# Transposes of xn and of the probabilities by DMA instead of TensorE, in a layernorm, attention and ternary FFN kernel

## The chip, the cores and the metric

The kernel runs on one core of a Trainium2 chip. A core has TensorE (PE in the profile) for matmuls, VectorE (DVE), ScalarE (ACT) and GpSimd (POOL) for work on tiles, SyncE (SP), which here only issues DMAs, and 16 DMA engines that all queues share. Each engine runs its own instruction stream in order and meets the others through semaphores. The metric is the device time of one execution in microseconds, lower is better.

## The reference

x is [4, 512, 512] in float32. For each of the four batches of 512 rows:

```python
xn = _layernorm(x, axis=-1)
q, k, v = split(xn @ Wqkv + bqkv)                 # 128 columns each
attn = softmax(q @ k.T / sqrt(128)) @ v
s = attn @ Wo + bo
gate_w, up_w, down_w = ternary weights * per-row scales     # FF = 1792
hidden = silu(xn @ gate_w.T) * (xn @ up_w.T)
g = silu(hidden @ down_w.T)
out = x + s * g
```

## The kernel before

A batch is four row tiles of 128 rows (index t) and, once transposed, four column chunks of 128 (index j). Matmul inputs are float16, and a float32 value is carried as two of them: a hi part, which is the value rounded, and a lo part, which is the difference. That is why each operand appears as xn_hi and xn_lo, pt_hi and pt_lo, hid_hi and hid_lo, and why products come in pairs or threes.

The order of work is written out by hand for each engine, in one loop over the batches. TensorE's backbone are the 14 FFN chunks (gate_chunk, 16 matmuls of 128x512 each, alternating PSUM banks, so that chunk c waits for VectorE to be done with chunk c-2), then down_group (140 pairs of matmuls in 5 pieces). The attention of batch b and the preparation of batch b+1 are put between chunks: scores after chunk 0; the transposes of the probabilities (transpose_probs, L780) after chunk 2; probabilities times v after chunk 3; the output projection after chunk 4; the transposes of the next batch's xn (transpose_xn, L721) after chunk 5; its projections to q and k (L733, L740) after chunk 6 and to v after chunk 7. A transpose on TensorE is a matmul with an identity; it takes float32 and lands in PSUM, from where ScalarE copies it out (xnT at L334, pt_hi at L366) and VectorE and GpSimd make the hi and lo parts (L520, L283, L547).

For each FFN chunk ScalarE computes a tanh (gate_tanh, L387), VectorE two products (L564 and L570, the second gives hidden), ScalarE hid_hi (L392) and GpSimd hid_lo (L299). The layernorm runs on VectorE ahead of its use: for batch 1 in batch 0's chunks 2 to 4 (layernorm_stats, _variance, _newton, _apply), for batch b+2 in chunks 9 to 12 of batch b. x has one buffer, x_sb, which is reloaded once TensorE has transposed it (xt_full). At the end of a batch finish_group combines the down projection, the attention and x, and SP stores it.

SP's queue, in order: x of batch 0, the attention weights, x of batch 1, two rows of constants, and then per batch the second copy of x (x_out), x of batch b+2, and the five stores.

Of the kernel before, what the change touches and what calls it, by code (L numbers as in the profile page):

```python
# [5 lines left out]
ALU = mybir.AluOpType  # L6
# [18 lines left out]
def gated_attention_ffn(nc, x, wqkv, bqkv, wo, bo, gate_t, up_t, down_t, gate_s, up_s, down_s, out):  # L25
# [20 lines left out]
    with ExitStack() as ctx:  # L46
# [43 lines left out]
        x_sb = sb("x_sb", [P, TT, H], F32)  # L90
        x_out = sb("x_out", [P, TT, H], F32)
        xnT = sb("xnT", [P, HC, S], F32)
# [21 lines left out]
        inv_sum = sb("inv_sum", [P, TT], F32)  # L114
        probs = sb("probs", [P, TT, S], F32)
        pt_sb = sb("pt_sb", [P, 2, TT, S], F16)
# [17 lines left out]
        pt_bank = side_bank  # L134
# [11 lines left out]
        x_loaded = [sem(f"x_loaded{t}") for t in range(TT)]  # L146
# [25 lines left out]
        xn_made = sem("xn_made")  # L172
        xt_full = sem("xt_full")
# [16 lines left out]
        probs_made = sem("probs_made")  # L190
        pt_full = sem("pt_full")
        pt_hi_made = sem("pt_hi_made")
        pt_lo_made = sem("pt_lo_made")
# [32 lines left out]
        def _(sp):  # L226
            def load_x(b, t):
                sp.dma_start(x_sb[:, t, :], x_tiles[b, t]).then_inc(x_loaded[t], 16)

            def reload_x(b):  # L230
                sp.wait_ge(xt_full, b * HC)
                for t in range(TT):
                    load_x(b, t)
# [12 lines left out]
            for t in range(TT):  # L246
                load_x(0, t)
# [4 lines left out]
            reload_x(1)  # L252
            sp.dma_start(bo_row[:], bo.to_broadcast([P, H])).then_inc(rows_loaded, 16)
            sp.dma_start(half_down_s[:], down_s.to_broadcast([P, H])).then_inc(rows_loaded, 16)
            for b in range(B):
# [8 lines left out]
        def _(pool):  # L264
# [15 lines left out]
            def take_xn_lo(b):  # L280
                for j in range(HC):
                    pool.wait_ge(xhi_made, b * HC + (j + 1))
                    nc.gpsimd.tensor_tensor(xn_lo[:, b % 2, j, :], xnT[:, j, :], xn_hi[:, b % 2, j, :],  # L283
                                            ALU.subtract).then_inc(xlo_made, 1)

# [16 lines left out]
            pool.wait_ge(x_loaded[TT - 1], 16)  # L302
            for k in range(2):
                load_gate_up(k)
            take_xn_lo(0)
# [4 lines left out]
            for b in range(B):  # L310
                for c in range(FC):
                    take_hidden_lo(b, c)
                    if b == 0 and c < 3:
                        load_gate_up(c + 4)
                    if b == 0 and 3 <= c < 3 + B:
                        load_down(c - 3)
                    if c == 4:
                        add_bo(b)
                    if b + 1 < B:
                        if c == 5:  # L320
                            take_xn_lo(b + 1)
                        if c == 6:
                            take_qkv_lo(b + 1, range(0, 2))
                        if c == 7:
                            take_qkv_lo(b + 1, range(2, 3))

        @block.scalar
        def _(act):
            def evacuate_xt(b, chunks=range(HC)):
                for j in chunks:  # L330
                    act.wait_ge(xt_full, b * HC + (j + 1))
                    if j == 0 and b >= 1:
                        act.wait_ge(xlo_made, b * HC)
# [19 lines left out]
            def exponentials(b, tiles):  # L353
                for t in tiles:
                    act.wait_ge(negmax_made, b * TT + (t + 1))
                    if t == 0 and b >= 1:
                        act.wait_ge(mixed_made, b * PC)
                    nc.scalar.activation(probs[:, t, :], row_bank(t), ACT.Exp, bias=neg_max[:, t:t + 1],
                                         scale=score_scale[:], accum_out=row_sum[:, t:t + 1]).then_inc(exp_made, 1)

            def take_pt_hi(b):
                for j in range(TT):
                    act.wait_ge(pt_full, b * TT + (j + 1))
                    if j == 0 and b >= 1:
                        act.wait_ge(out_made, b * PC)
                    nc.scalar.activation(pt_hi[:, j, :], pt_bank(j), ACT.Copy).then_inc(pt_hi_made, 1)  # L366
# [53 lines left out]
            evacuate_xt(0, range(0, 2))  # L420
            act.wait_ge(norm_step, NORM_STEPS)
            for n in range(3):
                if n == 1:
                    evacuate_xt(0, range(2, HC))
# [11 lines left out]
            for b in range(B):  # L436
                gate_tanh(b, 0)
                take_hidden_hi(b, 0)
                exponentials(b, range(0, 3))
                gate_tanh(b, 1)  # L440
                exponentials(b, range(3, TT))
                take_hidden_hi(b, 1)
                gate_tanh(b, 2)
                take_hidden_hi(b, 2)
                take_pt_hi(b)
                gate_tanh(b, 3)
                take_hidden_hi(b, 3)
                evacuate_o(b)
                gate_tanh(b, 4)
                take_hidden_hi(b, 4)  # L450
                evacuate_attn(b)
                gate_tanh(b, 5)
                take_hidden_hi(b, 5)
                if b + 1 < B:
                    evacuate_xt(b + 1)
                gate_tanh(b, 6)
                take_hidden_hi(b, 6)
                if b + 1 < B:
                    evacuate_q(b + 1)
                    evacuate_k(b + 1)  # L460
                gate_tanh(b, 7)
                take_hidden_hi(b, 7)
                if b + 1 < B:
                    evacuate_v(b + 1)
                for c in range(8, FC):
                    gate_tanh(b, c)
                    take_hidden_hi(b, c)
                finish_group(b)

        @block.vector  # L470
        def _(dve):
            def layernorm_stats(b):
                for t in range(TT):
                    dve.wait_ge(x_loaded[t], (b + 1) * 16)
                    last = nc.vector.bn_stats(stats[:, t, :], x_sb[:, t, :])
# [34 lines left out]
            def layernorm_apply(b):  # L510
# [405 lines left out]
```

## Time and profile before

| | |
|---|---|
| time, median of 3 runs | 399.67 us (397.21 to 399.7) |
| the profiled execution | 398.89 us |
| its span, first to last instruction | 396.8 us |
| mean granted TensorE clock | 0.985 |
| busy: PE, DVE, ACT, POOL | 382.2, 232.1, 134.4, 125.3 us |
| HBM traffic over the span | 63 GB/s |

A busy share is an average over stages with different limits, so TensorE's 96% says that it is the engine to follow, not where it loses time. That is read from the chain that ended last and from the timelines, below. A granted clock of 1.0 is 2.4 GHz, 0.5 is 1.2 GHz.

### The profile page before, as it was taken

Reading aid. Unit: us, or ns where it says so; the run is one execution under the profiler, and the core shown is the slowest. Engines: PE = TensorE matmul, PEld = TensorE weight load, DVE = VectorE, ACT = ScalarE, POOL = GpSimd, SP = SyncE. Lnnn points to the kernel's source line nnn. Section 1 sums busy time; section 2 is a strip of 40 time slices with the busy share of each in tenths; the row PEclk is TensorE's granted clock in tenths of the full one; section 3 lists DMA queues with packets and bytes.
Section 4 is the critical chain, followed back from the end, with each engine's and each line's share of the span. In section 5 each row is a group of like instructions: output and inputs, shape, how many; then the busy total and the mean of one; then the engine's idle time right before and its main releaser. Section 6 shows DMA issues by size and latency. Waiting matters only on the chain.

```text
span 396.8 us, 5221 instructions
## 1 busy us (share of the span) xinstructions
PE 382.2 (96%) x2078; PEld 202.2 (51%) x2078; DVE 232.1 (59%) x436; ACT 134.4 (34%) x235; POOL 125.3 (32%) x117
## 2 busy tenths in 40 slices
PE   8699967999999999999999999999999999999995
PEld 8355525454447455464447454554445554444445
DVE  5958798339546854638745774634425775434335
ACT  3425523233112544433311554333301364333101
POOL 4565455633200224733300124742310122533100
PEclk9899996999999999999999999999999999999999
DMA  8994866900011300300001400000000400000011
GB/s 228 220 241 57 106 61 88 145 2 0 0 55 40 121 0 0 107 0 2 0 27 55 132 2 0 2 0 2 0 26 29 149 11 0 0 2 0 0 55 53
DMA packets 23543, 20.00 MB, mean 50 GB/s; under 512 B 8800, under 2 KB 17504, under 8 KB 23520
## 3 DMA queue, kind: packets, MB, share of 16 engines
q0 software_dynamic: 14624, 5.51, 12.0%
q1 hardware_dynamic: 8464, 14.16, 10.8%
q8 instruction: 16, 0.26, 0.3%
q10 hardware_dynamic: 432, 0.02, 0.1%
q14 instruction: 7, 0.06, 0.0%
HBM read 20.99 MB, written 4.19 MB: 63 GB/s over the span
## 4 chain that ended last, share of the span: by engine, by line
PE 93%; DVE 3%; issue 2%; DMA 1%; ACT 0%; SPq 0%; DVEq 0%
PE psum L713 54%; PE psum L840 24%; PE psum L733 4%; PE psum L721 2%; PE psum L780 2%; PE psum L740 2%; DMA x_sb<-in_x 1%; PE psum L808 1%; PE psum L805 1%; PE psum L791 1%; PE psum L790 1%; PE psum L806 1%; PE psum L795 1%; DVE xn_hi L520 1%; DVE x_sb L514 0%
## 5 line engine op out<-in xcount | busy, mean ns | idle before, releaser
L299 POOL TENSOR_TENSOR hid_lo<-hidden,hid_hi 128x512 f16<-128x512 f32 x56 | 65.2, 1165 | 222.9 <-ACT hid_hi L392 222.9
L840 PE MATMUL psum<-down_w,hid_hi 128*128 128x512 f16 (+1 forms) x280 | 88.3, 337 | 0.0
L840 PE MATMUL psum<-down_w,hid_lo 128*128 128x512 f16 (+1 forms) x280 | 88.1, 336 | 0.0
L713 PE MATMUL psum<-xn_hi,gate_w 128*128 128x512 f16 x224 | 85.6, 382 | 0.0
L713 PE MATMUL psum<-xn_lo,gate_w 128*128 128x512 f16 x224 | 85.4, 381 | 0.0
L713 PE MATMUL psum<-xn_hi,up_w 128*128 128x512 f16 x224 | 84.9, 379 | 0.0
L713 PE MATMUL psum<-xn_lo,up_w 128*128 128x512 f16 x224 | 84.9, 379 | 0.0
L392 ACT ACTIVATE hid_hi<-hidden 128x512 f16<-128x512 f32 x56 | 35.3, 630 | 118.2 <-DVE hidden L570 118.2
L564 DVE SCALAR_TENSOR_TENSOR gate_act<-gate_act,psum 128x512 f32<-128x512 f32 x56 | 38.3, 684 | 43.6 <-ACT gate_act L387 43.4
L570 DVE SCALAR_TENSOR_TENSOR hidden<-gate_act,hid_scale,psum 128x512 f32<-128x512 f32 x56 | 41.8, 747 | 15.2 <-PE psum L713 14.2
L387 ACT ACTIVATE gate_act<-psum,tanh_scale 128x512 f32<-128x512 f32 x56 | 38.4, 686 | 26.7 <-PE psum L713 26.0
L579 DVE TENSOR_TENSOR probs<-psum,half_down_s 128x512 f32<-128x512 f32 (+1 forms) x20 | 11.7, 584 | 48.5 <-PE psum L840 48.1
L397 ACT ACTIVATE probs<-probs 128x512 f32<-128x512 f32 (+1 forms) x20 | 10.9, 546 | 81.2 <-DVE probs L579 81.2
L840 PEld LDWEIGHTS psum<-down_w,hid_lo 128*128 128x128 f16 x280 | 27.4, 98 | 21.5
L840 PEld LDWEIGHTS psum<-down_w,hid_hi 128*128 128x128 f16 x280 | 27.4, 98 | 21.5
L713 PEld LDWEIGHTS psum<-xn_hi,up_w 128*128 128x128 f16 x224 | 21.9, 98 | 26.5
L713 PEld LDWEIGHTS psum<-xn_lo,up_w 128*128 128x128 f16 x224 | 21.9, 98 | 26.4
L713 PEld LDWEIGHTS psum<-xn_hi,gate_w 128*128 128x128 f16 x224 | 22.1, 99 | 25.3 <-issue 0.8
L713 PEld LDWEIGHTS psum<-xn_lo,gate_w 128*128 128x128 f16 x224 | 22.1, 98 | 25.3 <-issue 0.6
L283 POOL TENSOR_TENSOR xn_lo<-xnT,xn_hi 128x512 f16<-128x512 f32 x16 | 20.6, 1313 | 5.1 <-DVE xn_hi L520 5.1
L524 DVE CAST qkv_hi<-wqkv_sb 128x512 f16<-128x512 f32 x12 | 7.8, 652 | 22.6 <-ACT wqkv_sb L340 12.0
L289 POOL TENSOR_TENSOR qkv_lo<-wqkv_sb,qkv_hi 128x512 f16<-128x512 f32 x12 | 13.9, 1154 | 12.1 <-DVE qkv_hi L524 12.1
(114 smaller groups left out, 431.2 us busy)
## 6 DMA issues: line engine op xcount, KB each, us to landing
x_sb<-in_x SPq DMA_DIRECT2D x16, 256.0 KB, 3.9
x_out<-in_x SPq DMA_DIRECT2D x16, 256.0 KB, 3.7
out<-x_out SPq DMA_DIRECT2D x12, 256.0 KB, 2.0
gate_w<-in_gate_t POOLq DMA_DIRECT2D x7, 256.0 KB, 5.1
up_w<-in_up_t POOLq DMA_DIRECT2D x7, 256.0 KB, 5.5
down_w<-in_down_t POOLq DMA_DIRECT2D x4, 448.0 KB, 6.0
out<-x_out SPq DMA_DIRECT2D x8, 128.0 KB, 1.7
wqkv_sb<-in_wqkv SPq DMA_DIRECT2D x2, 384.0 KB, 5.1
```

The costliest lines, as they stand in the source:

```text
L283: nc.gpsimd.tensor_tensor(xn_lo[:, b % 2, j, :], xnT[:, j, :], xn_hi[:, b % 2, j, :], ALU.subtract).then_inc(xlo_made, 1)
L289: nc.gpsimd.tensor_tensor(qkv_lo[:, n, :], qkv_f32[:, n, :], qkv_hi[:, n, :], ALU.subtract).then_inc(qkv_lo_made, 1)
L299: nc.gpsimd.tensor_tensor(hid_lo[:, c, :], hidden[:, c % 2, :], hid_hi[:, c, :], ALU.subtract).then_inc(lo_made, 1)
L387: nc.scalar.activation(gate_act[:, c % 2, :], gate_bank(c), ACT.Tanh, scale=tanh_scale[:, c:c + 1]).then_inc(gtanh_made, 1)
L392: nc.scalar.activation(hid_hi[:, c, :], hidden[:, c % 2, :], ACT.Copy).then_inc(hi_made, 1)
L397: nc.scalar.activation(y_tanh[:, n % 2, lo:hi], half_y[:, n % 2, lo:hi], ACT.Tanh).then_inc(ytanh_made, 1)
L564: nc.vector.scalar_tensor_tensor(out=gate_act[:, c % 2, :], in0=gate_act[:, c % 2, :], scalar=1.0, in1=gate_bank(c), op0=ALU.add, op1=ALU. ...
L570: nc.vector.scalar_tensor_tensor(out=hidden[:, c % 2, :], in0=gate_act[:, c % 2, :], scalar=hid_scale[:, c:c + 1], in1=up_bank(c), op0=ALU ...
L579: nc.vector.tensor_tensor(half_y[:, n % 2, lo:hi], down_bank(n, lo, hi), half_down_s[:, lo:hi], ALU.mult).then_inc(halfy_made, 1)
L713: last = nc.tensor.matmul(out, stationary, moving, start=(n == 0), stop=(n == len(terms) - 1))
L733: nc.tensor.matmul(bank, w[:, j, cols], xn_hi[:, b % 2, j, :], start=(j == 0 and w is wqkv_hi), stop=False)
L840: last = nc.tensor.matmul(down_bank(n, lo, hi), half[:, c, bass.ts(t, P)], down_w[:, c, lo:hi], start=(c == 0 and half is hid_hi), stop=(c ...
```

## The change

Three transposes of xn (batches 1 to 3; batch 0's stays on TensorE) and the four of the probabilities leave TensorE. In their place the values are split into hi and lo while they still lie in rows, each row tile of 128x512 float16 is written to SBUF, and SP issues a transposing DMA per tile and part, SBUF to SBUF: 8 per batch for the probabilities and 8 for the next batch's xn, 56 in all. The hi parts (probs_hi, xn_rows_hi) are made by ScalarE. probs_lo is made by VectorE in one operation from the probabilities, a scale per row (probs_scale) and probs_hi; the separate normalization goes. xn_rows_lo is made by GpSimd.

x gets two buffers (x_both), so that x of batch 1 is loaded right after the attention weights, x of batch 2 after batch 0's transposes, and x of batch 3 in batch 1. xnT, now used only for batch 0, shares the buffer of attn.

The pieces between the chunks move: probabilities times v from after chunk 3 to after chunk 5, the output projection from 4 to 6, the projections to q and k from 6 to 7, that to v from 7 to 8. ScalarE's, VectorE's and GpSimd's parts move with them. The xn row parts for batch 1 are made in chunks 4 and 5 of batch 0, those for batch b+2 in chunk 12. The loads of down_w on GpSimd's queue start in chunk 5 instead of 3.

```diff
@@ SP @@
+            def turn_xn(b):
+                if b >= 2:
+                    sp.wait_ge(up_full, (b - 1) * FC)
+                for t in range(TT):
+                    cols = bass.ts(t, P)
+                    sp.wait_ge(xrows_hi_made, (b - 1) * TT + (t + 1))
+                    sp.dma_start_transpose(xn_hi[:, b % 2, :, cols], xn_rows_hi[:, t, :]).then_inc(xhi_turned[t], 16)
+                    sp.wait_ge(xrows_lo_made, (b - 1) * TT + (t + 1))
+                    sp.dma_start_transpose(xn_lo[:, b % 2, :, cols], xn_rows_lo[:, t, :]).then_inc(xlo_turned[t], 16)
...
             for b in range(B):
                 load_x_out(b)
-                if b + 2 < B:
-                    reload_x(b + 2)
+                turn_probs(b)
+                if b + 1 < B:
+                    turn_xn(b + 1)
+                if b == 1:
+                    load_x(3)
                 store_group(b)
@@ GpSimd @@
+            def take_rows_lo(b):
+                for t in range(TT):
+                    pool.wait_ge(xrows_hi_made, (b - 1) * TT + (t + 1))
+                    if b >= 2:
+                        pool.wait_ge(xlo_turned[t], (b - 1) * 16)
+                    nc.gpsimd.tensor_tensor(xn_rows_lo[:, t, :], x_sb(b)[:, t, :], xn_rows_hi[:, t, :],
+                                            ALU.subtract).then_inc(xrows_lo_made, 1)
@@ ScalarE @@
+            def take_rows_hi(b, tiles=range(TT)):
+                for t in tiles:
+                    act.wait_ge(xn_made, b * TT + (t + 1))
...
+                    nc.scalar.activation(xn_rows_hi[:, t, :], x_sb(b)[:, t, :], ACT.Copy).then_inc(xrows_hi_made, 1)
+            def take_probs_hi(b, t):
+                act.wait_ge(pscale_made, b * TT + (t + 1))
...
+                nc.scalar.activation(probs_hi[:, t, :], probs[:, t, :], ACT.Copy,
+                                     scale=probs_scale[:, t:t + 1]).then_inc(probs_hi_made, 1)
...
                     gate_tanh(b, c)
                     take_hidden_hi(b, c)
+                    if c == 12 and b + 2 < B:
+                        take_rows_hi(b + 2)
@@ VectorE @@
-            def normalize(b, t):
...
+            def take_probs_lo(b, t):
+                dve.wait_ge(pscale_made, b * TT + (t + 1))
+                dve.wait_ge(probs_hi_made, b * TT + (t + 1))
...
+                nc.vector.scalar_tensor_tensor(out=probs_lo[:, t, :], in0=probs[:, t, :],
+                                               scalar=probs_scale[:, t:t + 1], in1=probs_hi[:, t, :],
+                                               op0=ALU.mult, op1=ALU.subtract).then_inc(probs_lo_made, 1)
@@ TensorE @@
             for b in range(B):
                 gate_chunk(b, 0)
                 scores(b)
-                gate_chunk(b, 1)
-                gate_chunk(b, 2)
-                transpose_probs(b)
-                gate_chunk(b, 3)
+                for c in range(1, 6):
+                    gate_chunk(b, c)
                 probs_times_v(b)
-                gate_chunk(b, 4)
+                gate_chunk(b, 6)
                 project_o(b)
-                gate_chunk(b, 5)
+                gate_chunk(b, 7)
                 if b + 1 < B:
                     pe.wait_ge(attn_read, (b + 1) * HT)
                     pe.wait_ge(attn_done, (b + 1) * HT)
-                    transpose_xn(b + 1)
-                gate_chunk(b, 6)
-                if b + 1 < B:
                     project_qk(b + 1)
-                gate_chunk(b, 7)
+                gate_chunk(b, 8)
```

In the listings that follow a row is a line of the program, the operation, what it writes and reads, the shape, and how often it stands in a row.

VectorE in batch 0, from chunk 4 (gate_act and hidden are a chunk's two products). Before:

```order
L564 SCALAR_TENSOR_TENSOR gate_act<-gate_act,psum 128x512
L570 SCALAR_TENSOR_TENSOR hidden<-gate_act,hid_scale,psum 128x512
L514 TENSOR_SCALAR x_sb<-x_sb,mean,rstd 128x512 x4
L679 TENSOR_SCALAR half_down_s<-half_down_s,w_unscale 128x512
L559 SCALAR_TENSOR_TENSOR attn<-psum,attn_scale,bo_row 128x512 x2
L564 SCALAR_TENSOR_TENSOR gate_act<-gate_act,psum 128x512
L570 SCALAR_TENSOR_TENSOR hidden<-gate_act,hid_scale,psum 128x512
L520 CAST xn_hi<-xnT 128x512 x4
```

The same place now, from chunk 4:

```order
L629 SCALAR_TENSOR_TENSOR gate_act<-gate_act,psum 128x512
L635 SCALAR_TENSOR_TENSOR hidden<-gate_act,hid_scale,psum 128x512
L576 TENSOR_SCALAR x_both<-x_both,mean,rstd 128x512 x2
L629 SCALAR_TENSOR_TENSOR gate_act<-gate_act,psum 128x512
L635 SCALAR_TENSOR_TENSOR hidden<-gate_act,hid_scale,psum 128x512
L576 TENSOR_SCALAR x_both<-x_both,mean,rstd 128x512 x2
L617 CAST oT_hi<-wo_sb 128x512
L619 TENSOR_TENSOR oT_lo<-wo_sb,oT_hi 128x512
L629 SCALAR_TENSOR_TENSOR gate_act<-gate_act,psum 128x512
L635 SCALAR_TENSOR_TENSOR hidden<-gate_act,hid_scale,psum 128x512
L624 SCALAR_TENSOR_TENSOR attn<-psum,attn_scale,bo_row 128x512 x2
```

The apply is in two halves around chunk 5, the split of the attention's output (oT_hi, oT_lo), which stood after chunk 3, follows the second half, the last part of the attention (attn) follows chunk 6 instead of 4, and the casts of xn_hi are gone.

GpSimd, the row of hid_lo that spans the end of batch 0 (chunk 8 on) and the start of batch 1. Before:

```order
L289 TENSOR_TENSOR qkv_lo<-wqkv_sb,qkv_hi 128x512 x2
L299 TENSOR_TENSOR hid_lo<-hidden,hid_hi 128x512
L289 TENSOR_TENSOR qkv_lo<-wqkv_sb,qkv_hi 128x512
L299 TENSOR_TENSOR hid_lo<-hidden,hid_hi 128x512 x11
L295 TENSOR_TENSOR attn<-attn,bo_row 128x512 x2
```

And now (chunks 9 to 12 are the four, chunk 13 the first of the eight):

```order
L334 TENSOR_TENSOR qkv_lo<-wqkv_sb,qkv_hi 128x512
L344 TENSOR_TENSOR hid_lo<-hidden,hid_hi 128x512 x4
L328 TENSOR_TENSOR xn_rows_lo<-x_both,xn_rows_hi 128x512 x4
L344 TENSOR_TENSOR hid_lo<-hidden,hid_hi 128x512 x8
L340 TENSOR_TENSOR attn<-attn,bo_row 128x512 x2
```

Four differences for the batch after the next now stand between the hid_lo of chunk 12 and that of chunk 13.

SP's queue in batch 0, from the second copy of x on. Before:

```order
L239 DMA x_out<-in_x 128x512 x4
L228 DMA x_sb<-in_x 128x512 x4
L244 DMA out_0<-x_out 128x512 x3
L244 DMA out_0<-x_out 128x256 x2
L239 DMA x_out<-in_x 128x512 x4
```

And now, where the pair of the first two transposes stands four times for each of the two tensors (the last pair of the probabilities and the first of xn are shown):

```order
L265 DMA_TRANSPOSE pt_sb<-probs_hi 128x4x128
L267 DMA_TRANSPOSE pt_sb<-probs_lo 128x4x128
L254 DMA_TRANSPOSE xn_hi<-xn_rows_hi 128x4x128
L256 DMA_TRANSPOSE xn_lo<-xn_rows_lo 128x4x128
L254 DMA_TRANSPOSE xn_hi<-xn_rows_hi 128x4x128
```

Between the second copy of x and the stores of a batch there are now sixteen transposing DMAs in a row.

## Rows read from the trace of the kernel before

**Rows 1.** Page, part 1: busy us, share of the span, instructions.
```profile
PE 382.2 (96%) x2078; PEld 202.2 (51%) x2078; DVE 232.1 (59%) x436; ACT 134.4 (34%) x235; POOL 125.3 (32%) x117
```

**Rows 2.** Chain that ended last, in order of time: start us, us, what.
```profile
10.21 1.93 DVE x_sb L514 x4
...
38.97 1.75 PE psum L780 x16
...
56.26 5.80 issue
62.06 3.65 PE psum L721 x16
65.71 4.49 PE psum L713 x16
70.20 3.45 PE psum L733 x16
73.66 1.73 PE psum L740 x8
...
102.24 24.24 PE psum L840 x140
...
156.72 1.75 PE psum L721 x16
158.46 3.47 PE psum L713 x16
...
165.70 1.73 PE psum L740 x8
```

**Rows 3.** Stretches: us, busy us by engine, granted clock, DMA share, GB/s.
```profile
62.06:68.00 5.94, 5.94 (x23) 4.36 (x24) 4.72 (x6) 2.72 (x5) 3.90 (x4) 0.53 0.21 47
...
126.48:218.53 92.05, 91.89 (x505) 47.62 (x504) 56.24 (x105) 31.89 (x55) 27.20 (x23) 1.00 0.11 35
```

**Rows 4.** Timeline of VectorE, batch 0: start us, us, what, idle before.
```profile
54.24 5.88 DVE L514 TENSOR_SCALAR x_sb<-x_sb,mean,rstd 128x512 f32<-128x512 f32 x4
...
60.55 1.41 DVE L559 SCALAR_TENSOR_TENSOR attn<-psum,attn_scale,bo_row 128x512 f32<-128x512 f32 x2
```

**Rows 5.** Timeline of GpSimd beside it.
```profile
57.34 2.49 POOL L295 TENSOR_TENSOR attn<-attn,bo_row 128x512 f32<-128x512 f32 x2
```

**Rows 6.** Groups by line: busy us, mean ns of one, idle before.
```profile
L299 POOL TENSOR_TENSOR hid_lo<-hidden,hid_hi 128x512 f16<-128x512 f32 x56 | 65.2, 1165 | 222.9 <-ACT hid_hi L392 222.9
...
L547 DVE TENSOR_TENSOR pt_sb<-psum,pt_sb 128x512 f16<-128x512 f32 x16 | 9.9, 682 | 4.7 <-ACT pt_sb L366 4.7
...
L366 ACT ACTIVATE pt_sb<-psum 128x512 f16<-128x512 f32 x16 | 8.2, 593 | 0.0
```

**Rows 7.** Instructions on gate_w: min, median, max ns, first and last start.
```profile
L713 PE MATMUL psum<-xn_hi,gate_w x224: 379/379/634, 25.9 to 366.1; 128*128 128x512 f16 x112
...
L274 POOL DMA_DIRECT2D gate_w<-in_gate_t x7: 760/780/915, 6.6 to 41.7; - x7
```

**Rows 8.** Page, parts 3 and 6: DMA queues; issues with KB and us to landing.
```profile
q0 software_dynamic: 14624, 5.51, 12.0%
...
x_sb<-in_x SPq DMA_DIRECT2D x16, 256.0 KB, 3.9
...
out<-x_out SPq DMA_DIRECT2D x8, 128.0 KB, 1.7
```

**Rows 9.** Stores on SP: min, median, max ns of an issue, first and last start.
```profile
L244 SPq DMA_DIRECT2D out<-x_out x20: 332/333/348, 111.3 to 394.6; - x20
```

**Rows 10.** Timeline of ScalarE, batch 0, second exponential's end.
```profile
33.20 0.19 ACT L358 ACTIVATION_READ_ACCUMULATOR probs<-psum,neg_max,score_scale 128x1 f32 x1
```

**Rows 11.** End of batch 0, timelines of VectorE and GpSimd.
```profile
100.18 2.75 DVE L514 TENSOR_SCALAR x_sb<-x_sb,mean,rstd 128x512 f32<-128x512 f32 x4
...
101.00 1.18 POOL L299 TENSOR_TENSOR hid_lo<-hidden,hid_hi 128x512 f16<-128x512 f32 x1 [2.80 <-ACT hid_hi L392]
105.05 1.15 POOL L299 TENSOR_TENSOR hid_lo<-hidden,hid_hi 128x512 f16<-128x512 f32 x1 [2.86 <-ACT hid_hi L392]
```

More of the change, by code:

```diff
@@ L114, in gated_attention_ffn @@
         inv_sum = sb("inv_sum", [P, TT], F32)
+        probs_scale = sb("probs_scale", [P, TT], F32)
         probs = sb("probs", [P, TT, S], F32)
+        probs_hi = sb("probs_hi", [P, TT, S], F16)
+        probs_lo = sb("probs_lo", [P, TT, S], F16)
         pt_sb = sb("pt_sb", [P, 2, TT, S], F16)
@@ L172, in gated_attention_ffn @@
         xn_made = sem("xn_made")
+        xrows_hi_made = sem("xrows_hi_made")
+        xrows_lo_made = sem("xrows_lo_made")
+        xhi_turned = [sem(f"xhi_turned{t}") for t in range(TT)]
+        xlo_turned = [sem(f"xlo_turned{t}") for t in range(TT)]
         xt_full = sem("xt_full")
@@ L189, in gated_attention_ffn @@
         inv_made = sem("inv_made")
[L190 to L193, printed above, removed]
+        pscale_made = sem("pscale_made")
+        probs_hi_made = sem("probs_hi_made")
+        probs_lo_made = sem("probs_lo_made")
+        phi_turned = [sem(f"phi_turned{t}") for t in range(TT)]
+        plo_turned = [sem(f"plo_turned{t}") for t in range(TT)]
         o_full = sem("o_full")
@@ L244, in store_group @@
                     sp.dma_start(out_tiles[b, t][:, lo:hi], x_out[:, t, lo:hi]).then_inc(out_stored[t], 16)
-            for t in range(TT):
-                load_x(0, t)
+            load_x(0)
             for n in range(2):
@@ L460, in _ @@
                     evacuate_k(b + 1)
-                gate_tanh(b, 7)
-                take_hidden_hi(b, 7)
+                gate_tanh(b, 8)
+                take_hidden_hi(b, 8)
                 if b + 1 < B:
                     evacuate_v(b + 1)
-                for c in range(8, FC):
+                for c in range(9, FC):
                     gate_tanh(b, c)
                     take_hidden_hi(b, c)
+                    if c == 12 and b + 2 < B:
+                        take_rows_hi(b + 2)
                 finish_group(b)
@@ L744, in project_qk @@
             def project_qk(b):
-                pe.wait_ge(xt_read, (b + 1) * HC)
+                if b == 0:
+                    pe.wait_ge(xt_read, HC)
+                else:
+                    for t in range(TT):
+                        pe.wait_ge(xhi_turned[t], b * 16)
                 project_hi(b, 0, Q_BANK)
                 project_hi(b, 1, K_BANK)
+                if b >= 1:
+                    for t in range(TT):
+                        pe.wait_ge(xlo_turned[t], b * 16)
                 project_lo(b, 0, Q_BANK, q_full)
@@ L853, in _ @@
             pe.wait_ge(identity_made, 2)
[L854 removed]
+            transpose_first_xn()
             project_qk(0)
```

233 lines of the change are left out of this document (123 added, 110 removed).

## The prediction

> **What bounds the kernel now.** I read the totals of the page first: TensorE is busy for 382.2 of 396.8 us, no other engine for more than 232 [rows 1]. So time goes only where TensorE loses work or loses a wait. The chain of waits comes next, since it lists TensorE's work in order of time and what interrupts it [rows 2]. The reader should see three things in it. Sixteen transposes of the probabilities (L780) stand in the chain for 1.75 us in each of the four batches, and sixteen transposes of xn (L721) for 1.75 us in batches 1 and 2. In batch 0 TensorE stands still for 5.80 us from 56.26, named "issue" because the trace shows no releaser. And the work behind that hole is slow: the same transposes take 3.65 us, the next FFN chunk 4.49 instead of 3.45. The table of stretches says why: the granted clock of 62 to 68 us is 0.53, the 1.2 GHz level, after 5.8 us without a matmul [rows 3].
>
> What ends the hole is read on VectorE's timeline [rows 4]. TensorE's program asks there for attn_done, which VectorE sets in L559; that ends at 60.55 + 1.41 = 61.96, and TensorE starts at 62.06. VectorE is late because the layernorm of batch 1 lies in the middle of batch 0's chunks (its apply alone takes 5.88 us), and the apply is long because GpSimd works at the same time: its third and fourth pieces cannot end before GpSimd's sum at 57.34 to 59.83 is over [rows 5]; at the start, without company, four pieces took 1.93 us [rows 2].
>
> **What the change takes from TensorE.** Probabilities: 4 x 1.75 = 7.00 us. Transposes of xn, batch 0: from 56.26 to 70.20 TensorE does 3.45 us of chunk work that stays; 13.94 - 3.45 = 10.49 us go (hole 5.80, transposes 3.65, slow chunk 1.04). Batches 1 and 2: 1.75 us each, and the projection of q and k behind chunk 6 takes 167.43 - 161.93 = 5.50 us where batch 0's took 3.45 + 1.73 = 5.18, the 0.32 being a wait for xn_hi; 2 x 2.07 = 4.14. Sum 21.63 us. The profiled execution took 398.89 us (span 396.8 and 2.1 around it), 0.8 below the median of 399.67 and inside the range of the runs, so 377.3 is the time if nothing new is late.
>
> **What it adds elsewhere, and what hides it.** ScalarE copies 16 probs_hi instead of 16 pt_hi and 12 row tiles instead of 12 xnT tiles, all 128x512 copies of about 0.6 us [rows 6]: nothing, in sum. GpSimd swaps 12 differences for 12 of the same form. VectorE loses 16 normalizations and 12 casts and gains 16 small scalings; probs_lo stands for pt_lo at about 0.7 us [rows 6]. x of batch 1 is loaded some 9 us earlier on SP, behind the weights in the same queue; the gate weights that it may slow are issued from 6.6 us and first read at 25.9 [rows 7], so I cost it at nothing, and at up to 1 us if that cover were gone.
>
> The 56 transposing DMAs are the open price. Each moves 128 KB, SBUF to SBUF, in order on SP. Call P the time that one holds the queue, and take 3 us from the last issue to its landing (the trace shows 1.7 for a 128 KB store and 3.9 for a 256 KB load [rows 8]). Lower end: a plain store's issue on SP, 0.33 us [rows 9]. Upper end: queue 0, with short packets, spent 12.0% of 16 x 396.8 us on 14624 of them, 52 ns each; as 512 pieces of 256 bytes a tile costs 512 x 52 / 16 = 1.7 us, as pieces of 128 bytes 3.3 [rows 8]. I take 1.7, since a transpose must cut its rows and queue 0 is the row nearest to that. Now the deadlines, in times of batch 0. Scores end at 38.97 - 2 x 3.45 = 32.07. The second exponential has been read out by 33.4 [rows 10], so the first probs_hi exists at 34.0. Chunks 1 to 5 now run through, to 49.32; there all four hi tiles must have landed, and 8 matmuls of 3.45 / 16 = 0.216 us, 1.7 us, later the lo tiles. Hi: 34.0 + 6P + 3 = 47.2 at my P; lo: 34.0 + 7P + 3 = 48.9 against 51.05. The last tile is not made before about 41.6 (VectorE's chunk 1, then three probs_lo with their small steps), which leaves 7 us for one DMA. Behind them on the same queue stand the eight of xn. TensorE wants their hi half after 2.6 + 3.45 + 2.6 + 3.45 us more, at 61.4, lo at 64.9: 34.0 + 14P + 3 = 60.8 and 62.5. So at 1.7 us all waits are zero, though by under a microsecond; the limits are P = 1.74 for xn and 2.0 for the probabilities. In batch 0 the xn tiles are made late (below, the last lo at about 59.7), which still leaves 5 us. The stores of a batch stand behind all this on SP, but are due only at the end of the batch; x of batch 3 lies behind the xn DMAs of batch 1 and is first read in chunk 9, some 15 us later.
>
> The Trainium skill has two rules that pull apart here. "Advanced Engine Details and Errata", X-Bar Transpose (TRN2), says that transposing DMAs are as fast as regular ones; by that P is near the lower end and my sum stands. "VectorE: DVE Perf Modes", The three transpose paths, gives 1309 ns for one 128x128 block by DMA against 390 ns on TensorE; as four blocks one after the other P would be an estimated 5.2 us, and the sum of the first rival below would come to some 545. No row here shows either.
>
> VectorE's queue in batch 0 still carries batch 1's layernorm. By my count of durations the probabilities put its chunk 2 at 43.0, statistics end at 45.5, chunk 3 at 47.0, variance and Newton steps at 49.8, chunk 4 at 51.2, two apply pieces at 52.1, chunk 5 at 55.2, the other two at 56.6 (GpSimd's differences interleave), oT_hi at 57.0. TensorE is ready for the output projection at about 55.7, and chunk 5 waits 0.3 us before that: together 2 us late. Bounds: 0, and 8.7 (today's hole and its slow clock). I take 2.0, no clock loss, because chunks 6 and 7 now lie between the steps.
>
> Chunk 12 of batches 0 and 1 gets four copies on ScalarE and four differences on GpSimd before chunk 13's. Today VectorE's apply runs from 100.18 to 102.93, chunk 13's hid_lo starts at 105.05 and ends at 106.20, and the down projection that starts at 102.24 asks for it at its 27th matmul, 102.24 + 26 x 0.216 = 107.86 [rows 2, 11]. So there are 1.7 us of slack. Four differences of 1.16 [rows 6] behind chunk 12's end at 102.18 are 4.6 us of GpSimd, and their inputs come through apply and copies, which GpSimd's own work holds up: hid_lo of 13 ends at 109.1 to 110.2. Bounds 0 and 2.5 us, taken 1.8, twice: 3.6.
>
> Sum: 377.3 + 2.0 + 3.6 = 382.9, say **383 us**, 4% faster.
>
> **The rivals.** First, the DMA queue takes TensorE's place as the bound: P above the limits. The waits sum to 14P - 24.4 in each of batches 0 to 2 and 7P - 14.05 in batch 3, 49P - 87.3 in all, which eats the 16 us of gain at P = 2.1. With 128-byte pieces (3.3 us) that is 74 us: about 450. For it: no row shows a transposing DMA, and short packets are dear. Against it: 256-byte pieces stay below. Chance 0.20 (0.02 of it within 1%).
>
> Second, batch 0's hole stays as long as now, because VectorE and GpSimd still meet over the same layernorm: 8.7 instead of 2.0, 390 us. For it [rows 4, 5]; against it, the two extra chunks. Chance 0.08.
>
> Third, a P between 1.74 and 2.1 eats part: 383 to 399. Chance 0.06.
>
> Fourth, probs_lo waits for GpSimd. pt_lo read PSUM and one tile in SBUF; probs_lo reads two tiles in SBUF while GpSimd works on chunks 0 and 1: two differences of 1.16 us a batch, up to 9 us, 392. For it: the apply pieces are held that way [rows 4, 5]; against it, TensorE needs chunk 2's gate only by its chunk 4, and no row has such a pair overlapping. Chance 0.05. The Trainium skill, "SBUF — State Buffer", on the shared port pair, counts VectorE operations with two SBUF inputs among those that block, or are blocked, for a whole instruction; by it the time would be that 392.
>
> **How the numbers follow.** Forecast 0.61 (376.5 to 391). A measurement of this kernel can tell about 1%, so faster means under 395.7: 0.61 + 0.08 + 0.05 + half of the third = 0.77. Within 1%: the other half and the sliver of the first, 0.05. Slower: 0.18. The range 375 to 398 takes in the forecast, the second and fourth rivals, most of the third and the scatter of the runs shown, 0.8 together.
>
> **What would show it.** Right: no L780 rows, L721 only in batch 0, TensorE without a hole of more than 3 us between 30 and 390, a granted clock of 1.00 from 25 us on, a period of batch 1 near 90 us in place of 92.05 [rows 3], and short waits of TensorE for o_hi in batch 0 and for hid_lo at the end of batches 0 and 1. Wrong: TensorE waiting for transposing DMAs ahead of L857 or the q and k projection, with the issues on SP more than 2 us apart.

## The result, and the profile after

| | before | after |
|---|---|---|
| time, median of 4 runs | 399.36 us | 384.97 us |
| ratio, with its 95% interval | | 0.9644 (0.961 to 0.9679) |
| the profiled execution | 398.89 us | 385.46 us |
| its span | 396.8 us | 383.7 us |

The changed kernel is 3.6% faster; 383 us was forecast. The span fell by 13.1 us, where the sum had 21.63 of gain and 5.6 of new cost, 16.0. So the profile is read for 3 us that the sum did not have. One execution among the experiments, of the kernel with the down_w loads later, took 393.05 us at a lower granted clock (0.944), a slow state of the chip, and is left out of that kernel's median and ratio. Line numbers are now those of the changed kernel.

The totals answer to [rows 1]: TensorE has 13 us less work and still fills the span.

```profile
PE 369.2 (96%) x1966; PEld 188.4 (49%) x1966; DVE 215.7 (56%) x424; ACT 135.9 (35%) x235; POOL 124.9 (33%) x117
```

One row for each batch, from the start of its first FFN chunk to that of the next batch (the last to the end of the down projection). Columns as in [rows 3]: length, busy time by engine, granted clock, DMA share, GB/s.

```profile
23.11:121.86 98.75, 93.44 (x522) 46.65 (x519) 61.20 (x129) 35.12 (x60) 45.12 (x42) 0.98 0.57 78
121.86:210.87 89.01, 88.39 (x473) 44.05 (x472) 52.59 (x101) 32.38 (x55) 27.05 (x23) 1.00 0.23 60
210.87:299.09 88.22, 88.22 (x474) 44.16 (x472) 42.77 (x75) 30.25 (x51) 22.22 (x19) 1.00 0.19 48
299.09:379.47 80.38, 80.36 (x401) 38.96 (x398) 40.94 (x72) 28.27 (x48) 18.75 (x16) 1.00 0.15 41
```

Of the same stretches of before, batch 1 stands in [rows 3]; the other three:

```profile
23.34:126.48 103.14, 97.33 (x553) 52.16 (x551) 68.57 (x131) 32.67 (x56) 39.54 (x36) 0.97 0.44 64
218.53:310.57 92.04, 91.88 (x505) 47.65 (x504) 47.47 (x79) 32.03 (x55) 27.18 (x23) 1.00 0.07 24
310.57:392.72 82.15, 82.11 (x417) 40.70 (x414) 41.70 (x73) 28.11 (x48) 18.75 (x16) 1.00 0.08 26
```

Batch 2 lost 3.82 us and batch 3 lost 1.77: the 1.75 of the probabilities in each, and 2.07 of xn in batch 2. There TensorE waits for nothing. Batch 1 lost 3.04, that is 0.78 less than batch 2; batch 0, where 12.24 us were to go, lost 4.39. What TensorE waits for after the start of batch 0 is in three rows (total us, times, longest):

```profile
PE psum L803 <- DMA xn_hi<-xn_rows_hi: 2.7, 1, 2.7
PE psum L874 <- DVE oT_hi L617: 1.8, 1, 1.8
PE psum L909 <- POOL hid_lo L344: 1.3, 2, 0.6
```

A wait costs a little more than such a row shows; I take the step between the starts of two matmuls less the 0.216 us of an undisturbed one. Measured so, there is 1.99 ahead of the output projection (L874), 2.91 ahead of the q and k projection (L803), 0.79 at the end of batches 0 and 1 (L909), and two steps of 0.21 in batch 0. The chain of waits shows what stands in the way at L803, and what comes behind it:

```profile
57.20 2.73 POOL xn_rows_lo L328 x2
59.93 1.16 SPq L256
61.13 5.12 DMA xn_hi<-xn_rows_hi
66.38 5.30 PE psum L803 x16
...
101.13 0.64 ACT hid_hi L443
101.84 1.16 POOL hid_lo L344
103.05 18.80 PE psum L909 x114
```

The last hi tile of batch 1's xn leaves SP at 61.13 and lands 5.12 us later. TensorE had been done with chunk 7 at 63.47. The chain names GpSimd at 59.93, where its pair of differences ends, as what came last. The issue times on SP, further below, show another cause: the lo tile ahead was issued at 59.82, before that end, and from 54.65 to 62.44 seven tiles go out one right behind the other. ScalarE had made the last hi tile by 57.64; it stood 3.5 us behind the tiles ahead of it. GpSimd held the queue only once, for 0.7 us ahead of 54.65.

The 16 matmuls behind the wait take 5.30 us instead of 3.45, since the granted clock falls (steps of 0.43 us between matmuls, the 1.2 GHz level):

```profile
62.00:66.00 4.00, 1.63 (x8) 0.55 (x6) 1.44 (x2) 1.26 (x2) 3.96 (x5) 1.00 1.00 109
66.00:72.00 6.00, 5.62 (x19) 2.23 (x20) 0.00 (x0) 0.00 (x0) 3.02 (x3) 0.72 1.86 165
```

The account closes: 21.63 of gain, less 5.32 of holes in batch 0's middle, less 1.85 of slow clock, less 1.58 at the two ends, plus 0.23 by which batch 0 starts earlier, is 13.1 us.

The transposing DMAs themselves: the instruction on SP (min, median, max ns; first and last start), then the time from issue to landing (us).

```profile
L254 SPq DMA_TRANSPOSE xn_hi<-xn_rows_hi x12: 1190/1266/1890, 52.8 to 238.0; - x12
...
DMA to landing us min/median/max: 2.3/2.4/5.1
```

When SP waits for nothing, they follow each other every 1.31 us: 58.50 + 1.32 is 59.82.

```profile
54.65 1.19 SPq L256 DMA_TRANSPOSE xn_lo<-xn_rows_lo  x1
55.89 1.27 SPq L254 DMA_TRANSPOSE xn_hi<-xn_rows_hi  x1
57.20 1.26 SPq L256 DMA_TRANSPOSE xn_lo<-xn_rows_lo  x1
58.50 1.27 SPq L254 DMA_TRANSPOSE xn_hi<-xn_rows_hi  x1
59.82 1.27 SPq L256 DMA_TRANSPOSE xn_lo<-xn_rows_lo  x1
61.13 1.27 SPq L254 DMA_TRANSPOSE xn_hi<-xn_rows_hi  x1
62.44 1.26 SPq L256 DMA_TRANSPOSE xn_lo<-xn_rows_lo  x1
```

Last the two places where VectorE is late. In batch 0, ahead of the output projection, the last to come is ScalarE's copy wo_sb (L425, 55.93 to 56.60). It stands on ScalarE behind chunk 5's hid_hi, which waits for VectorE's hidden:

```profile
54.61 0.75 DVE L635 SCALAR_TENSOR_TENSOR hidden<-gate_act,hid_scale,psum 128x512 f32<-128x512 f32 x1
55.28 1.20 DVE L576 TENSOR_SCALAR x_both<-x_both,mean,rstd 128x512 f32<-128x512 f32 x2
56.64 0.43 DVE L617 CAST oT_hi<-wo_sb 128x512 f16<-128x512 f32 x1 [0.15 <-ACT wo_sb L425]
```

At the end of batch 0, to compare with [rows 11], VectorE's apply, and GpSimd's differences beside it:

```profile
94.76 3.60 DVE L576 TENSOR_SCALAR x_both<-x_both,mean,rstd 128x512 f32<-128x512 f32 x4
```

```profile
96.73 4.86 POOL L328 TENSOR_TENSOR xn_rows_lo<-x_both,xn_rows_hi 128x512 f16<-128x512 f32 x4
101.84 1.15 POOL L344 TENSOR_TENSOR hid_lo<-hidden,hid_hi 128x512 f16<-128x512 f32 x1 [0.24 <-ACT hid_hi L443]
```

### The profile page after: what moved, and what is told of

Same layout as the page of the kernel before. It is cut to its first block, busy times and chain, and to the rows that moved or that the text cites. A ratio compares the mean times of both kernels' runs of the same rounds, so it can differ in the third digit from the quotient of the medians.

```text
span 383.7 us, 5109 instructions
## 1 busy us (share of the span) xinstructions
PE 369.2 (96%) x1966; PEld 188.4 (49%) x1966; DVE 215.7 (56%) x424; ACT 135.9 (35%) x235; POOL 124.9 (33%) x117
## 4 chain that ended last, share of the span: by engine, by line
PE 78%; DVE 12%; ACT 3%; DMA 3%; POOL 1%; issue 1%; SPq 1%; DVEq 0%
PE psum L783 45%; PE psum L909 22%; PE psum L803 4%; DVE x_both L576 2%; DVE hidden L635 2%; PE psum L810 2%; DVE gate_act L629 2%; DMA xn_hi<-xn_rows_hi 1%; DMA x_both<-in_x 1%; DVE rs_y L569 1%; ACT xn_rows_hi L403 1%; POOL xn_rows_lo L328 1%; DVE stats L537 1%; ACT probs_hi L416 1%; PE psum L874 1%
## 5 line engine op out<-in xcount | busy, mean ns | idle before, releaser
L909 PE MATMUL psum<-down_w,hid_hi 128*128 128x512 f16 (+1 forms) x280 | 88.4, 336 | 1.3 <-POOL hid_lo L344 1.3
L909 PE MATMUL psum<-down_w,hid_lo 128*128 128x512 f16 (+1 forms) x280 | 88.1, 336 | 0.0
L909 PEld LDWEIGHTS psum<-down_w,hid_hi 128*128 128x128 f16 x280 | 27.4, 98 | 23.5 <-POOL hid_lo L344 2.2
L909 PEld LDWEIGHTS psum<-down_w,hid_lo 128*128 128x128 f16 x280 | 27.4, 98 | 21.3
L611 DVE SCALAR_TENSOR_TENSOR probs_lo<-probs,probs_scale,probs_hi 128x512 f16<-128x512 f32 x16 | 11.9, 747 | 7.8 <-DVE probs_scale L603 4.1
```

What stands on the lines that cost most here:

```text
L611: nc.vector.scalar_tensor_tensor(out=probs_lo[:, t, :], in0=probs[:, t, :], scalar=probs_scale[:, t:t + 1], in1=probs_hi[:, t, :], op0=ALU ...
L909: last = nc.tensor.matmul(down_bank(n, lo, hi), half[:, c, bass.ts(t, P)], down_w[:, c, lo:hi], start=(c == 0 and half is hid_hi), stop=(c ...
```

## The experiments

All but one are edits of the changed kernel. Each ratio is to the kernel before, run again beside it (medians 397.70 to 398.49 us there, 399.36 in the result above), so rows are compared by their ratios; the changed kernel's is 0.9644 (0.961 to 0.9679).

| run | median us | ratio, 95% interval |
|---|---|---|
| down_w loads later | 382.49 | 0.961 (0.9556 to 0.9664) |
| statistics early | 384.7 | 0.9661 (0.9607 to 0.9715) |
| transposing DMAs in halves | 434.24 | 1.0914 (1.0864 to 1.0965) |
| xn_rows_lo last | 383.65 | 0.9647 (0.9604 to 0.969) |
| hi tiles first | 383.79 | 0.9621 (0.9591 to 0.9652) |
| before, statistics early | 395.22 | 0.992 (0.9891 to 0.995) |
| four edits together | 379.63 | 0.9513 (0.948 to 0.9545) |
| layernorm ahead of the loop | 379.57 | 0.9523 (0.95 to 0.9546) |
| the same, down_w later | 379.29 | 0.9505 (0.9455 to 0.9555) |
| five edits | 377.84 | 0.9478 (0.9438 to 0.9519) |

Single edits worth 1 to 3 us lie inside each other's intervals, so what they show is read at the place in the trace, not from the median.

**Is the price of a transposing DMA paid by the piece or by the byte?** Every one of the 56 became two, each with half the columns.

```diff
-  sp.dma_start_transpose(pt_hi[:, :, cols], probs_hi[:, t, :]).then_inc(phi_turned[t], 16)
+  for h in range(2):
+      sp.dma_start_transpose(pt_hi[:, 2 * h:2 * h + 2, cols],
+                             probs_hi[:, t, bass.ts(h, S // 2)]).then_inc(phi_turned[t], 16)
```

> Each transposing DMA becomes two of half the columns, 112 of 64 KB in place of 56 of 128 KB; the bytes are the same. If the 1.31 us that one holds SP's queue are paid per 128x128 block, each half costs about 0.65 us and the time stays at 385 us. If they are paid per instruction, a tile costs 2.6 us, above the limits of 1.74 and 2.0 us: by the sum 49P - 87 with P = 2.6 and 0.6 us less for the faster landing in each batch, 35 to 40 us more, 420 to 425 us, with TensorE waiting for the probabilities ahead of L857 and for xn ahead of L803 in every batch.

It took 434.24 us. SP issues the halves at the price of the whole ones (a row is a pair):

```profile
145.29 2.53 SPq L271 DMA_TRANSPOSE pt_sb<-probs_lo  x2
147.87 2.53 SPq L268 DMA_TRANSPOSE pt_sb<-probs_hi  x2
```

The waits of TensorE:

```profile
PE psum L807 <- DMA xn_hi<-xn_rows_hi: 24.3, 3, 11.0
...
PE psum L861 <- DMA pt_sb<-probs_hi: 16.8, 4, 4.9
```

So at these two sizes the price is paid by the instruction. This is also the first rival of the prediction, put on the chip: a tile now holds the queue for 2 x 1.31 = 2.62 us, for which 49P - 87.3 gives 41.1 us of waits; the rows give 24.3 + 16.8 = 41.1. The equal totals are partly luck: by batch the waits are 15.9, 10.2, 11.0 and 4.0 us, where the formula has 12.3 three times and 4.3. The spans differ by 48.5 us. TensorE's idle time grew by 35.9 of them (50.4 us in place of 14.5, as some waits of the changed kernel are gone), and its busy time by 12.6 (381.8 us in place of 369.2), at a mean granted clock of 0.947 in place of 0.991. The forecast of 420 to 425 us had no term for the clock and came out 9 to 14 us too low.

**What stretched the landing to 5.1 us?** First theory: the load of down_w, which GpSimd issues at 60.98, as the tile is issued at 61.13.

```diff
-  if b == 0 and 5 <= c < 5 + B:
-      load_down(c - 5)
+  for q in {7: (0, 1), 8: (2,), 9: (3,)}.get(c, ()) if b == 0 else ():
+      load_down(q)
```

> The four loads of down_w on GpSimd's queue move from chunks 5 to 8 of batch 0 to chunks 7, 7, 8 and 9; nothing else. Theory A (the last transposing DMAs of batch 1's xn land in 5.1 us instead of 2.4 because the loads of down_w share the DMA engines with them): the last hi tile lands at 61.1 + 2.4 = 63.5, TensorE's hole ahead of the q and k projection falls from 2.9 to under 0.5 us, its clock stays at 1.0, together 4.5 us less, about 380.5 us. Theory B (the transposing DMAs are late because eight of them stand in one queue and the last tiles are made late by VectorE): nothing changes, 385 us, the landing stays near 5 us.

The tile, issued at 61.93, lands in 2.4 us, and the wait at L803 is gone. The time lies between the two expectations because a slow stretch came all the same, now behind the hole at the output projection (from 58.88 to 62.29 each step is 0.43 instead of 0.216, a loss of 1.7 us):

```profile
58.00:62.00 4.00, 3.94 (x11) 1.42 (x12) 2.26 (x4) 2.46 (x5) 4.00 (x4) 0.61 0.47 102
```

The other way to part the two is to issue the tile ahead of the load.

```diff
-  hi0 lo0 hi1 lo1 hi2 lo2 hi3 lo3        (SP's order of batch 1's xn)
+  hi0 lo0 hi1 lo1 hi2 hi3 lo2 lo3
```

> In batch 1's turning of xn alone SyncE issues the hi halves of rows tiles 2 and 3 ahead of the lo halves (hi0 lo0 hi1 lo1 hi2 hi3 lo2 lo3), so that the last hi tile leaves 1.3 us earlier, at about 59.8 us; nothing else is changed. Theory A, the 2.9 us hole ahead of the q and k projections is that tile's landing, stretched to 5.1 us by the load of down_w that is issued at 60.98: ahead of that load it lands in 2.5 us, at 62.3, the hole and the slow stretch behind it (1.85 us) go, and the time is about 380.2 us. Theory B, the landing takes 5 us there whatever is beside it: it lands at 64.9, a hole of some 1.6 us stays, and the time is 383.5 us. Rival C, the lo tiles take the place of the hi tile as the last to come: 384.5 to 385.5 us.

TensorE no longer waits for a hi tile. It waits for the last lo tile: that one met the load instead (the chain of waits).

```profile
62.87 6.50 DMA xn_lo<-xn_rows_lo
...
69.51 1.89 PE psum L813 x8
```

That is rival C by its cause: one wait took another's place. It is shorter, though: the last matmul ahead of it starts at 67.14, so the step is 2.37, less 0.216 is 2.15, where 2.91 stood. The clock stayed at 1.00 behind it, and the profiled span is 1.9 us shorter.

Two later kernels give the same pair again. Both make batch 1's xn early; in the second the loads of down_w are moved as well.

> The kernel with batch 1's layernorm ahead of the loop and its normalization in chunks 2 and 3, and now the loads of down_w moved to chunks 7 to 9, nothing else. Theory A, a transposing DMA lands late where a weight load is in flight: with the first load of down_w no longer issued at 56.29, the last hi tile (issued at 57.08, landed 6.4 us later) lands in 2.4 to 2.7 us, at 59.7, and its hole of 0.5 us goes: 379.0 us. Theory B, the landing is long because SyncE's queue has 16 transposing DMAs in a row there: it stays at 5 us or more, and the time at 379.6 us.

In the first, the last hi tile is issued at 57.08, beside a load issued at 56.29:

```profile
DMA to landing us min/median/max: 6.4/6.4/6.4
```

In the second, at 57.69, with the first load at 67.05, the same tile:

```profile
DMA to landing us min/median/max: 2.4/2.4/2.4
```

and the wait for it is gone. In that second kernel the last hi tile of the probabilities, issued at 44.47 beside loads issued at 43.23 and 44.00, landed in 7.5 us, and TensorE waited 0.4 us for it. The first hi tile of xn stands beside loads of gate_w and up_w (47.20 and 47.97; the tile at 47.14), and is long too:

```profile
DMA to landing us min/median/max: 7.7/7.7/7.7
```

So theory A holds for the tiles that were moved: 2.4 us with no weight load in flight, 5.1 to 7.7 where one was issued within 1.5 us of them. It is not the whole of it. In the changed kernel two tiles of the probabilities behind the loads issued at 32.01 and 32.79 took only 4.4 and 3.6 us, and in batches 1 and 2, where no weights are loaded any more, five of the 32 tiles took 3.0 to 4.5. The longest of these is the tile issued at 140.56:

```profile
140.56 1.22 SPq L254 DMA_TRANSPOSE xn_hi<-xn_rows_hi  x1
DMA to landing us min/median/max: 4.5/4.5/4.5
```

From 140 to 146 us the profile shows, besides the transposes, a single packet, of an instruction queue:

```profile
q8 instruction: 1, 0.02, 1.4%
```

At the other two places with such tiles (223 to 226 and 233 to 238 us) it shows one as well. That this packet held them is an argument from the times alone, and no run tried it; TensorE did not wait for these tiles. As a time, 379.29 against 379.57 decides nothing.

**What makes the hole ahead of the output projection?** VectorE's statistics of batch 1 were moved from chunk 2 to a gap ahead of the loop.

```diff
+  if n == 2: layernorm_stats(1)          (between the casts of k and v, ahead of the loop)
   take_qkv_hi(0, n)
...
-  if b == 0: layernorm_stats(1)          (behind chunk 2)
```

> The four statistics instructions of batch 1's layernorm (2.46 us) move on VectorE from behind chunk 2 of batch 0 to ahead of the loop, between the casts of k and v. Theory A (VectorE's queue sets the wait for oT_hi, the landing beside the weight loads sets the wait for xn): the 2.0 us hole ahead of the output projection goes, TensorE then reaches the q and k projection 2 us earlier and waits there as long as before or longer, since the xn tiles come 2 us earlier and still land slowly: 383 us. Theory C (VectorE's lateness is behind both holes): both go, with the slow clock, about 378.5 us.

The small step ahead of L874 went and the hole there fell from 1.99 to 1.22 us, where theory A had it gone. The median did not follow, for two reasons in the trace: the q and k projection still starts when its tile lands (at 66.32, with the slow clock behind it), and batch 0 started 0.94 us later, as in some other runs, the one with the down_w loads among them. The larger gain, 378.5 us, falls with that: the last hi tile left SP at 61.06, beside the load issued at 60.93, and again landed in 5.1 us.

**And the ends of batches 0 and 1?** The differences xn_rows_lo of batch b+2 were put behind chunk 13.

```diff
-  if c == 12 and b + 2 < B:              (GpSimd)
+  if c == 13 and b + 2 < B:
       take_rows_lo(b + 2)
```

> GpSimd makes the four xn_rows_lo for the batch after the next behind chunk 13's hid_lo instead of ahead of it (batches 0 and 1). Theory A (GpSimd's four differences delay hid_lo of chunk 13, by standing ahead of it and by holding VectorE's apply, 3.60 us instead of 2.75): the hole of 0.8 us at the end of the down projection's first piece goes in both batches, 383.4 us. Rival (ScalarE's four copies ahead of tanh 13 set it): the holes stay at 0.5 us or more, 384.5 us.

Both holes are gone, and VectorE's row says how: without GpSimd's differences beside it the apply is back at its length of [rows 11], where one hid_lo of GpSimd runs beside it, as here.

```profile
94.76 2.75 DVE L576 TENSOR_SCALAR x_both<-x_both,mean,rstd 128x512 f32<-128x512 f32 x4
```

hid_lo of chunk 13 starts at 101.06 instead of 101.84, 0.78 earlier; the hole was 0.79. GpSimd's queue, free at 101.59, was only 0.24 us short of being the limit itself.

**How much of the gain would the old path have given?** The kernel before, with its TensorE transposes, and batch 1's statistics, variance and Newton steps ahead of the loop.

> The kernel before, with TensorE's transposes kept, and only batch 1's layernorm sums, variance and Newton steps moved ahead of the loop over batches. My sum gave the 5.80 us hole of batch 0 and the 1.04 us that its slow chunk lost to a late VectorE, and said that the change removes it. Theory A, the late VectorE is the whole of that hole: without any transposing DMA the kernel gains 5.8 + 1.0 us, 392.6 us. Rival B, the hole comes back at the next thing that is late (VectorE's normalization of all four rows tiles in chunk 5 and the copies behind it): 396 us or more, and then the new path through the DMA is what removed it.

395.22 us is in the middle. The hole of 5.80 us fell to 2.56, and 0.83 us of new waits came up where the probabilities were now late. What is left of the hole is the apply, as long as in [rows 4], and the step behind it that sets attn_done:

```profile
51.20 5.89 DVE L514 TENSOR_SCALAR x_sb<-x_sb,mean,rstd 128x512 f32<-128x512 f32 x4
...
57.52 1.41 DVE L559 SCALAR_TENSOR_TENSOR attn<-psum,attn_scale,bo_row 128x512 f32<-128x512 f32 x2
```

In the changed kernel the same four pieces take 1.00 + 1.20 us, in two places where little of GpSimd's work meets them. This better place for VectorE's work alone was thus worth some 3 us (398.31 to 395.22), where the change gave 14; another place for the apply was not tried on the old path.

**Do the cures add?** The four edits above (loads later, hi tiles first, statistics early, xn_rows_lo last) in one kernel:

> The changed kernel with four edits together: down_w loads moved to chunks 7 to 9, hi halves of tiles 2 and 3 issued first, batch 1's layernorm sums ahead of the loop, and xn_rows_lo of batch b+2 made after chunk 13. Theory A, the holes are separate and the gains add: 2.91 + 1.85 at the q and k projections, 0.98 of the two holes ahead of it (as moving the sums gave alone), 1.58 at the two ends of batches, 7.3 us in all: 377.6 us. Rival B, the slow stretch of the clock comes behind whichever hole is left, as it did when down_w was moved (2.1 us lost behind the 2.0 us hole at the output projection): about 379.7 us.

The profiled run took 377.65 us, as theory A has it, and its trace has one hole left, 1.22 and 0.21 us at the output projection, and no slow stretch behind it. The other three runs took 379.5 to 379.9, as rival B has it, with lower mean clocks (0.988 to 0.990 against 0.993); where in them the time lies no trace shows. The median is thus rival B's; that its cause is rival B's too is not shown.

The other way to the same end, all of batch 1's layernorm early:

```diff
+  layernorm_stats(1), _variance(1), _newton(1)   (ahead of the loop)
...
+  layernorm_apply(1, range(0, 2))                (behind chunk 2, was 4)
+  layernorm_apply(1, range(2, TT))               (behind chunk 3, was 5)
```

> The changed kernel with batch 1's layernorm sums, variance and Newton steps all ahead of the loop, its normalization two chunks earlier (behind chunks 2 and 3, with the copies on ScalarE and GpSimd), so that the transposing DMAs of xn follow those of the probabilities at once and VectorE has nothing of batch 1 between chunk 5 and the output projection; xn_rows_lo of batch b+2 after chunk 13; the loads of down_w and SyncE's order stay. Theory A: every hole of batch 0's middle goes (0.21 + 1.99 + 0.21 + 2.91, with the 1.85 us of slow clock behind them) and both holes at the ends of batches (1.58): 8.75 us less than 384.97, 376.2 us. Rival B: VectorE's work ahead of the loop and in chunks 1 to 3 delays the hidden chunks there, with holes of 1 to 2 us ahead of chunks 2 to 4: 377.5 to 379 us.

379.57 us: rival B, a little above its range. The middle's holes went but for 0.53 us, but VectorE came to chunk 0 only at 30.67 (29.40 where the statistics alone were moved), and 1.00 us of TensorE went ahead of 44.08, waiting for VectorE's gate_act. Batch 0 itself started 1.05 us later than in the changed kernel.

The last kernel is the four edits and one more: in chunk 5 the attention output comes ahead of hid_hi on ScalarE, and ahead of the second apply on VectorE.

```diff
-  layernorm_apply(1, range(2, TT)); split_o(b)
+  split_o(b); layernorm_apply(1, range(2, TT))
```

> The kernel with four edits (down_w loads in chunks 7 to 9, hi tiles of batch 1 first, layernorm sums ahead of the loop, xn_rows_lo after chunk 13) and one more: in chunk 5 ScalarE takes the attention output out of PSUM ahead of hid_hi, and VectorE splits it ahead of the normalization of rows tiles 2 and 3. Theory A: the last hole, 1.43 and 0.42 us of steps at the output projection, is VectorE's queue and nothing else; it goes (1.2 us over the pitch of 0.216), the xn tiles 2 and 3 are made 1.1 us later but still land ahead of the q and k projections: 1.2 us less than the four edits, 378.4 us by the medians. Rival B: the tiles made later land late, and the hole stands at the q and k projections in its place: 379.5 us.

377.84 us, theory A, and 1.7% less than the changed kernel by the ratios (0.9478 against 0.9644, intervals apart). The hole ahead of the output projection is down to 0.17 us. As ScalarE's order was changed with VectorE's, it is not shown which of the two did it. From 57.7 us on the chain is TensorE alone through the end of batch 0:

```profile
57.73 3.45 PE psum L786 x16
61.18 3.45 PE psum L806 x16
64.63 1.73 PE psum L813 x8
66.36 23.40 PE psum L786 x144
89.76 24.27 PE psum L912 x140
```

Its span is 375.2 us, and 396.8 - 21.63 is 375.2 too: what the sum called the time "if nothing new is late" can be had, to within a microsecond: 0.6 us of the agreement is an earlier start of batch 0 than in the kernel before.

## Why the prediction came out as it did

- **The gains, 21.63 us: right.** Batches 2 and 3 lost 3.82 and 1.77 us against 3.82 and 1.75, and the last kernel, almost without holes, comes within 0.6 us of the span that the sum gives.
- **The price of a transposing DMA, P = 1.7 us: right in its consequence, too high in size.** Measured 1.31. The limits of 1.74 and 2.0 were not reached, and TensorE never waited for the probabilities. That decided the sign of the result, and the halves, at 2.62, are above the limits and wait in every batch, within 4 us of the formula in each. The way to 1.7 was wrong: it was worked out from bytes, and halves cost as much as whole tiles; that it fell just below the limit of 1.74 was luck. The estimate of 5.2 us, four blocks one after the other, did not come either, as a whole tile of four blocks holds the queue for 1.31.
- **The landing, 3 us: wrong at the place where it mattered.** 2.4 us in the median, 5.1 beside a weight load.
- **"In batch 0 the xn tiles are made late ..., which still leaves 5 us": this step failed.** It took the last lo tile, made at about 59.7 (measured 59.92), and its late deadline, as if a tile went out when it is made. But the tiles of xn come faster than SP takes them: from 54.65 on they queue at 1.31 us each, the last hi tile, made by 57.64, goes out at 61.13 and was wanted at 63.47, and the last lo tile goes out at 62.44. With a landing of 2.4 the hi tile would have come within 0.1 us of its time; with 5.1 it was 2.91 late, and 1.85 us of slow clock followed. 4.8 us that the sum did not have.
- **Middle of batch 0, 2.0 us for VectorE's queue, "no clock loss": the size was right, the clock was not.** 1.99 us at the output projection and 0.42 around it; but the holes in that stretch come to 5.32, and the clock fell, 0.72 from 66 to 72 us, where the prediction's sign of being right was 1.00 from 25 us on.
- **Ends of batches 0 and 1, 3.6 us: right mechanism, over-sized.** 1.58. hid_lo was expected 1.2 to 2.3 us after it is asked for; the apply grew by 0.85 us only. The batch-1 period forecast from this was 90, and 89.01 came.
- **probs_lo held by GpSimd (fourth rival): not seen.** Its 16 instructions take 731 to 753 ns. In each batch two of them meet one hid_lo of GpSimd, and it is this hid_lo that takes 1.26 instead of 1.16:

```profile
38.88 0.75 DVE L611 SCALAR_TENSOR_TENSOR probs_lo<-probs,probs_scale,probs_hi 128x512 f16<-128x512 f32 x1 [0.79 <-ACT probs_hi L416]
```

```profile
39.38 1.26 POOL L344 TENSOR_TENSOR hid_lo<-hidden,hid_hi 128x512 f16<-128x512 f32 x1 [5.83 <-ACT hid_hi L443]
```

  A tenth of a microsecond on GpSimd, where the rival had one or two whole differences on VectorE: the two come so that only an end or a start overlaps. The Trainium skill, "SBUF — State Buffer", SBUF: two separate sides, makes the one that comes second wait for the other's instruction; by it hid_lo would lose the 0.25 us from 39.38 to the end of probs_lo at 39.63. Its row is only 0.10 longer than the usual 1.16, so the trace shows less than that. The apply meets GpSimd for longer: its four pieces take 1.93 us with nothing beside them [rows 2], 2.75 beside one hid_lo [rows 11], and 3.60 beside the differences as well.

That 383 us is so close to 385 is in part luck, because two misses partly cancel: 7.17 us in the middle of batch 0 where 2.0 stood, 1.58 at the ends where 3.6 stood. Together 3.1 us too little cost, 0.2 of which an earlier start gave back.

Open remains when the clock falls. Behind the same hole of 1.99 us at the output projection it stayed at 1.00 in the changed kernel and fell once down_w was moved; ahead of the q and k projection it fell behind a hole of 2.91 us, and behind one of 2.15 (hi tiles first) it stayed. I have no experiment that separates these, and would cost a hole of 2 to 3 us at its length, plus nothing to 1.9 us. Whether the instruction packets lengthen a landing, as a weight load does, is open too.

## What to carry to other kernels

Moving transposes from TensorE to a DMA queue turns TensorE's time into queue time: count the transposing instructions ahead of each deadline, times the 1.31 us of one, which here was the same for 128x512 and 128x256, so that the larger tile was the cheaper. Start the count where the tiles begin to come faster than the queue takes them, and do it for every tile of a group, not only for the last one made: the one with the early deadline may stand behind others. And look at what other queue moves bulk data in the microseconds around the last landing, for that transfer may be the one to move.

## What the runs showed of the hardware

- A transposing DMA of float16, SBUF to SBUF, holds SP's queue for 1.27 us (1.31 from one to the next), for 128x512 and for 128x256 alike; a plain store is issued in 0.33 [rows 9]. It lands in 2.4 us, beside 1.7 for a 128 KB store [rows 8]. The Trainium skill, "Advanced Engine Details and Errata", X-Bar Transpose (TRN2), has these DMAs as fast as regular ones; here the landing is 0.7 us longer than that of the store, and the queue is held about four times as long.
- Beside a weight load on GpSimd's queue the landing grows, to as much as 7.7 us, and it is back at 2.4 where the load is moved away. Five landings with no weight load in flight took 3.0 to 4.5.
- Four apply pieces of VectorE take 1.93 us alone, 2.75 beside one hid_lo of GpSimd and 3.60 beside its differences as well, with the same instruction and shape.
